# Graph network kernel: the transposed layout of the masked picks, one bias product, and six and five gathered tiles in turn

### What does this kernel compute?

```python
w = jax.nn.relu(edgefeats @ fnet_w1 + fnet_b1) @ fnet_w2 + fnet_b2
W = w.reshape(-1, nc, nc)                    # 16 x 16 for each edge
...
for _ in range(NREPEATS):                    # 2
    xj = hx[edge_src]
    m = jnp.einsum('ei,eio->eo', xj, W)
    agg = jax.ops.segment_sum(m, edge_dst, num_segments=n_nodes)
    agg = agg * inv_deg[:, None]
    hx = _gru_cell(agg, hx, gru_w_ih, gru_w_hh, gru_b_ih, gru_b_hh)
```

### What does the change do?

- `picked` is laid out features first, then the 13 candidates. The mask product still runs through the candidates in the order of PSUM, so its neighbouring results are now written 52 bytes apart; the sum over the 13 now reads neighbours, where before it read 64 bytes apart. The bytes and the number of elements are the same.
- The chunks gather 6 and 5 tiles in turn, so every second chunk has 9 tiles to pick and not 8. That needs a fifth pick bank; it takes the bank in which ScalarE showed the window to VectorE, and the window now stands behind the results in the slot bank.
- The window sums of `x` for the bias go to a column range of their own for each tile, in sums of 420 columns (360 before). One bias product of 84 columns replaces four of 24 or 18. The ranges that nobody writes are set to zero once a round.
- ScalarE copies the messages of the last chunk before it copies the next window.

```diff
-POOL_T = (6, 6)
+POOL_T = (6, 5)
...
-        picked = carve(PE_MAX * FEAT * LOWS).rearrange("p (j b f) -> p j b f", f=FEAT, b=LOWS)
+        picked = carve(PE_MAX * FEAT * LOWS).rearrange("p (j f b) -> p j f b", f=FEAT, b=LOWS)
...
-        sums_sb = [carve(TW + XC) for s in range(2)]
+        sums_sb = [carve(TW + SLOTS) for s in range(2)]
...
-        sum_bank, window_bank, slot_bank, place_bank, pick_bank = *bank[0:4], bank[4:8]
+        sum_bank, slot_bank, place_bank, pick_bank = bank[0], bank[2], bank[3], bank[4:8] + bank[1:2]
+        window_shows = slot_bank[:, SPAN * 2:SPAN * 2 + SLOTS]
...
                             copy_sums(g, c, s)
+                            if later(c, 1):
+                                copy_msg(g, c - 1, 1 - s)
                             if within(c, 1):
                                 copy_window(g, c + 1, 1 - s)
-                            if later(c, 1):
-                                copy_msg(g, c - 1, 1 - s)
...
                     nc.vector.tensor_tensor(
-                        picked[:, j:j + m, :, :], pick_bank[j // 2][:, 0:m * LOWS * FEAT].rearrange("p (j b f) -> p j b f", j=m, f=FEAT),
+                        picked[:, j:j + m, :, :].rearrange("p j f b -> p j b f"), pick_bank[j // 2][:, 0:m * LOWS * FEAT].rearrange("p (j b f) -> p j b f", j=m, f=FEAT),
...
-                nc.vector.tensor_reduce(xsrc[r][:, POOL_T[s]:CH, :], picked[:, 0:mine, :, :].rearrange("p j b f -> p j f b"), AX.X, ALU.add).then_inc(xsrc_ready, 1)
+                nc.vector.tensor_reduce(xsrc[r][:, POOL_T[s]:CH, :], picked[:, 0:mine, :, :], AX.X, ALU.add).then_inc(xsrc_ready, 1)
...
+                    nc.vector.memset(sum_bank[:, TW:TW + SLOTS], 0.0)
...
-                    q, at = j % 4, TW + j // 4 * WIN
+                    q, at = j % 4, TW + j * WIN
...
                 for r in range(4):
-                    mm(slot_bank[r * 32:(r + 1) * 32, 0:SLOTS], w2q[:, r, :], part[:, r, :], start=True, stop=False,
+                    mm(slot_bank[r * 32:(r + 1) * 32, 0:SLOTS], w2q[:, r, :], part[:, r, :], start=True, stop=(r > 0),
                        tile_position=(0, 32 * r), skip_group_check=True)
-                for q in range(4):
-                    mine = len(range(q, CH, 4))
-                    to = slot_bank[q * 32:(q + 1) * 32, 0:SLOTS].rearrange("p (j n) -> p j n", n=WIN)[:, q:CH:4, :]
-                    last = mm(to, b2_rows[:, q, :], sums_sb[s][:, TW:TW + mine * WIN].rearrange("p (j n) -> p j n", n=WIN),
-                              start=False, stop=True, tile_position=(0, 32 * q), skip_group_check=True)
-                last.then_inc(slotted, 1)
+                mm(slot_bank[0:32, 0:SLOTS], b2_rows[:, :], sums_sb[s][:, TW:TW + SLOTS], start=False, stop=True,
+                   tile_position=(0, 0), skip_group_check=True).then_inc(slotted, 1)
```

More of the change, by code:

```diff
@@ L41 @@
 TW = CH * QW
-XC = -(-CH // 4) * WIN
 XW = CH * WIN * FEAT
@@ L148, in gnn_kernel @@
         w2q = sb("w2q", [P, 4, HIDDEN])
-        b2_rows = sb("b2_rows", [P, 4, HIDDEN])
+        b2_rows = sb("b2_rows", [P, HIDDEN])
         fold = sb("fold", [P, FEAT])
@@ L319, in _ @@
                      (slot_matrix, slot_in), (turned[:, :], xg_in), (gw1_blocks, gw1_in), (keys[:, :], keys_in),
-                     (gw2_blocks[:, :], gw2_in), (b2_rows[:, :, :], b2_four), (w2q[:, :, :], w2_four), (fold[:, :], fold_in),
+                     (gw2_blocks[:, :], gw2_in), (b2_rows[:, :], b2_four), (w2q[:, :, :], w2_four), (fold[:, :], fold_in),
                      (wih[:, :], wih_t),
@@ L471, in copy_window @@
                 act.wait_ge(window_copied, c + (1 + g * CHUNKS))
-                nc.scalar.activation(window_bank[:, 0:SLOTS], window[s], ACT.Copy).then_inc(window_shown, 1)
+                nc.scalar.activation(window_shows, window[s], ACT.Copy).then_inc(window_shown, 1)
             def copy_sums(g, c, s):
@@ L477, in copy_sums @@
                     act.wait_ge(slotted, c + (g * CHUNKS - 1))
-                nc.scalar.activation(sums_sb[s], sum_bank[:, 0:TW + XC], ACT.Copy).then_inc(sums_copied, 1)
+                nc.scalar.activation(sums_sb[s], sum_bank[:, 0:TW + SLOTS], ACT.Copy).then_inc(sums_copied, 1)
             def copy_msg(g, c, s):
@@ L743, in widen @@
                     xsrc[r][:, 0:CH, :].rearrange("p j (o i) -> p j o i", o=1).to_broadcast([P, CH, WIN, FEAT]),
-                    window_bank[:, 0:SLOTS].rearrange("p (j n o) -> p j n o", n=WIN, o=1).to_broadcast([P, CH, WIN, FEAT]),
+                    window_shows.rearrange("p (j n o) -> p j n o", n=WIN, o=1).to_broadcast([P, CH, WIN, FEAT]),
                     ALU.mult).then_inc(xwin_ready, 1)
@@ L1190 @@
     w2_four[:, :, :, 0:FEAT] = flat("L1_gnn_fnet_w2", (HIDDEN, 4, 4, FEAT)).transpose(1, 0, 2, 3)
-    b2_four = np.zeros((4, 32, 4, 32), np.float32)
+    b2_four = np.zeros((4, 32, 32), np.float32)
     fold = np.zeros((4, 32, FEAT), np.float32)
     for q in range(4):
-        b2_four[q, 0:FEAT, q, 0:FEAT] = flat("L1_gnn_fnet_b2", (FEAT, FEAT))
+        b2_four[q, 0:FEAT, 0:FEAT] = flat("L1_gnn_fnet_b2", (FEAT, FEAT))
         fold[q, 0:FEAT, :] = np.eye(FEAT)
@@ L1211 @@
         "w2": flat("L1_gnn_fnet_w2", (HIDDEN, FEAT * FEAT)), "b2": flat("L1_gnn_fnet_b2", (1, FEAT * FEAT)),
-        "w2_four": w2_four.reshape(P, 4, HIDDEN), "b2_four": b2_four.reshape(P, 4, 32), "fold": fold.reshape(P, FEAT),
+        "w2_four": w2_four.reshape(P, 4, HIDDEN), "b2_four": b2_four.reshape(P, 32), "fold": fold.reshape(P, FEAT),
         "wih_t": turned("L1_gnn_gru_w_ih", (GATES, FEAT)), "whh": diagonal(turned("L1_gnn_gru_w_hh", (GATES, FEAT)), GROUP),
```

### What does the profiler show before the change?

The page is one execution under the profiler, slowest core; times in us unless marked ns, Lnnn a source line. Parts: engine busy times, 40 slices in busy tenths (PEclk is TensorE's granted clock), DMA queues, the critical chain, the costliest instruction groups (busy, mean ns, idle before and its releaser), DMA issues.

```text
span 1312.9 us, 66741 instructions
## 1 busy us (share of the span) xinstructions
PE 1066.6 (81%) x26926; PEld 949.2 (72%) x26927; DVE 1187.6 (90%) x1958; ACT 302.4 (23%) x878; POOL 670.1 (51%) x700
## 2 busy tenths in 40 slices
PE   2888888675898888888888885798999989989974
PEld 1556655574787877777877775587888888888874
DVE  8899999635999999999999994899999999999993
ACT  0767767300111111111111111111111111111111
POOL 0000000001777777777777750677777777777740
PEclk9999999786899999999999995899999999999995
DMA  2222222202233222322233210232322332322310
GB/s 65 76 93 90 86 93 90 87 16 77 54 70 68 66 66 66 66 66 67 68 70 67 72 39 24 67 81 62 78 66 68 80 66 66 78 70 66 78 17 8
DMA packets 76077, 87.16 MB, mean 66 GB/s; under 512 B 18439, under 2 KB 60512, under 8 KB 76000
## 3 DMA queue, kind: packets, MB, share of 16 engines
q1 hardware_dynamic: 53728, 80.28, 20.3%
q0 software_dynamic: 22272, 5.75, 5.6%
HBM read 71.35 MB, written 14.60 MB: 65 GB/s over the span
## 4 chain that ended last, share of the span: by engine, by line
DVE 35%; PE 23%; issue 12%; DVEq 5%; ACT 0%
PE psum L1017 12%; DVE arena L720 11%; DVE arena L715 9%; DVE arena L741 8%; PE psum L1034 4%; PE psum L1039 2%; PE psum L1158 2%; DVE arena L687 2%; DVEq L667 1%; PE psum L1049 1%; DVE arena L679 1%; DVEq L715 1%; DVE arena L732 1%; DVE arena L674 1%; DVE arena L693 1%
## 5 line engine op out<-in xcount | busy, mean ns | idle before, releaser
L428 POOL DMA_INDIRECT arena<-table_dram,arena x696 | 669.9, 962 | 597.2 <-DVE arena L679 369.5
L1017 PE MATMUL psum<-rings,arena 128*128 128x208 bf16 (+1 forms) x5568 | 511.3, 253 | 7.4 <-DVE arena L687 5.8
L1017 PEld LDWEIGHTS psum<-rings,arena 128*128 128x128 bf16 x5568 | 482.9, 99 | 22.1 <-issue 10.0
L720 DVE TENSOR_REDUCE arena<-arena 128x128 f32<-128x1664 f32 x116 | 346.4, 2986 | 4.0
L715 DVE TENSOR_TENSOR arena<-psum,arena 128x416 f32<-128x416 f32 x464 | 242.0, 578 | 12.0 <-PE psum L1017 8.0
L1034 PE MATMUL psum<-arena 128*32 128x24 f32 x12992 | 172.4, 193 | 82.0 <-DVE arena L741 70.4
L1034 PEld LDWEIGHTS psum<-arena 128*32 128x32 f32 x12992 | 145.2, 110 | 107.3 <-issue 94.5
L741 DVE TENSOR_TENSOR arena<-arena,psum 128x1344 f32<-128x1344 f32 x116 | 178.2, 1536 | 0.1
L456 ACT ACTIVATE arena<-psum 128x416 f32 x272 | 146.9, 540 | 63.0 <-ACT arena L456 39.9
L478 ACT ACTIVATE arena<-psum 128x360 f32<-128x360 f32 x116 | 54.8, 472 | 354.0 <-PE psum L1039 354.0
L490 ACT ACTIVATE arena<-psum 84x16 f32<-84x16 f32 x116 | 21.1, 181 | 430.0 <-PE psum L1063 430.0
(11 more groups left out here) (151 smaller groups left out, 782.0 us busy)
## 6 DMA issues: line engine op xcount, KB each, us to landing
arena<-keys_dram SPq DMA_DIRECT2D x116, 256.0 KB, 3.5
arena<-hidden_dram SPq DMA_DIRECT2D x116, 224.0 KB
hidden_dram<-fresh SPq DMA_DIRECT2D x68, 192.0 KB, 1.9
arena<-table_dram,arena POOLq DMA_INDIRECT x696
edges_sb<-in_edge_t SPq DMA_DIRECT2D x68, 78.0 KB
table_dram<-rings SPq DMA_DIRECT2D x4, 200.0 KB, 1.9
fresh<-in_dst SPq DMA_DIRECT2D x1, 408.0 KB
gidx<-in_src SPq DMA_DIRECT2D x1, 408.0 KB
```

What stands on the lines that cost most here:

```text
L428: pool.indirect_dma_start(out=xsrc[r][:, j, :], out_offset=None, in_=rows[ph], in_offset=bass.IndirectOffsetOnAxis(ap=idx[r][:, j:j + 1], ...
L720: nc.vector.tensor_reduce(xsrc[r][:, POOL_T[s]:CH, :], picked[:, 0:mine, :, :].rearrange("p j b f -> p j f b"), AX.X, ALU.add).then_inc(xs ...
L1017: last = mm(pick_bank[j // 2][:, at:at + (t1 - t0) * FEAT], key_hot[s][:, a * EC + j * P:a * EC + (j + 1) * P], parts[:, k, t0:t1, :], sta ...
```

### How fast was the old version?

| what | value |
|---|---|
| median of 3 runs | 1316.35 us (1314.72 to 1318.42) |
| profiled execution: time, span | 1314.73 us, 1312.9 us |
| VectorE busy | 1187.6 us (90%) |
| TensorE busy (matmul) | 1066.6 us (81%) |
| GpSimd busy | 670.1 us (51%) |
| ScalarE busy | 302.4 us (23%) |
| mean granted TensorE clock | 0.943 |

### What was expected?

VectorE bounds before; with the change TensorE was to bound: 1316 - 70 (waits) + 31 (more picks) - 6 = 1271 us, taken as 1268 us for smaller VectorE waits; 8 times in 10 between 1245 and 1302 us.

### Faster or slower?

The edit cost 2.0% of the run time.

The changed kernel takes 1343.34 us (median of 4 runs, 1342.03 to 1346.88) against 1317.38 us for the kernel before, timed in the same sitting: ratio 1.0199, interval 1.0167 to 1.0232. It is slower by 26 us. The forecast was 1268 us.

A forecast was written before the change was run, and what follows sets the result against it.

The forecast's parts named there:

- Who bounds the kernel before: Message rounds: VectorE sets the pace, 7.64 us a chunk; GpSimd close at 7.4 us, TensorE idles only 0.6 us of it.
- The sum over neighbours: VectorE's sum over the candidates: 1664 elements read as neighbours take 1.9 us, 1.1 us less a chunk.
- The writes of the product taken as free: VectorE's mask product: its stepped writes cost nothing, so VectorE needs some 0.8 us less and gets ahead of TensorE.
- The ninth tile: Every second chunk: 31 us more TensorE picks while its 70.4 us of waits go; VectorE gives back about 0.3 us.
- The way to the other side: Product's 52-byte writes cost 0.7 ns an element, VectorE stays the bound, 35 us more make 1350 us; slower 0.19.
- the single bias product: One bias product on TensorE in place of several gives back a few us, 6 us in the forecast's sum.

### Why was the prediction wrong?

**The main cause.** The change took 1.1 us a chunk from VectorE's sum and put almost all of it back into VectorE's product, so the engine that set the pace stayed the same, and the ninth tile in every second chunk then came on top of it. The product of two tiles rose from 578 to 887 ns because it now writes SBUF every 52 bytes. With the ninth tile taken out of the change the kernel took 1313.5 us, with it 1343.3 us, so that tile costs 30 us; all the rest of the change together is worth 0.4% in the other direction (ratio 0.9964 to the kernel before).

| layout of the product | 6 and 6 gathered tiles | 6 and 5 gathered tiles | the ninth tile |
|---|---|---|---|
| writes SBUF every 52 bytes (as changed) | 1313.5 us | 1343.3 us | +30 us |
| reads PSUM every 64 bytes, writes neighbours | 1280.8 us | 1258.1 us | -23 us |

**Who bounds the kernel before: right.** VectorE was said to be without gaps and TensorE and GpSimd close behind. GpSimd was closer than the 7.4 us a chunk that it was given. In the second round its gathers follow each other without a pause, and from one chunk's to the next's it takes 7.64 us, as long as VectorE's chunk (an index wait of 0.30 us is no more than the gap between any two gathers):

```profile
1012.44 0.94 POOL L428 DMA_INDIRECT arena<-table_dram,arena  x1 [0.30 <-DVE arena L679]
...
1020.08 0.95 POOL L428 DMA_INDIRECT arena<-table_dram,arena  x1 [0.30 <-DVE arena L679]
```

With the product at 582 ns and the sum at 1886 ns, the bound moved to TensorE (66% of the chain that ended last) with the ninth tile, and to GpSimd (26%, and 67.5 us of waits for gathered rows) without it.

**The sum over neighbours: right.** 1.9 us was forecast for 1664 elements from 1.04 ns an element and 0.15 us fixed; it measured 1886 ns, and 2103 ns for 1872 elements, which is 217 / 208 = 1.04 ns an element. The one row that the prediction gave for this, 571 ns for 400 elements, can't be split into the two by itself.

**The writes of the product taken as free: the step that failed.** The prediction let VectorE get ahead of TensorE on the condition that the product's stepped writes were free. The profile before had shown what a 64-byte step costs a VectorE read of SBUF: 2986 ns for the sum over 1664 elements, which take 1886 ns as neighbours. None of the rows it rested on had stepped writes of single elements, and the prediction took them as free without a row for it. They cost (887 - 578) / 416 = 0.74 ns an element by the single instruction, or 3.09 - 2.06 = 1.03 us for the four of a chunk, against 1.10 us gained in the sum. The four took, in the timeline before:

```profile
1021.10 2.06 DVE L715 TENSOR_TENSOR arena<-psum,arena 128x416 f32<-128x416 f32 x4
```

That the step in SBUF is the cause, and not the ninth tile or the banks, is shown from two sides. With the new layout alone in the kernel before, with eight tiles and the old banks, the product took 886 ns. With the whole change kept and only the order within the product turned, it took 582 ns, and the kernel 1258.1 us. The Trainium skill, "SBUF — State Buffer", section "Door 1: The DMA port swizzle", says that SBUF is accessed in 16-byte lines and that each access that crosses to a new line pays a penalty. The trace agrees for reads and, as it turned out, for writes: 64 and 52 bytes are both beyond a line.

**The ninth tile: a wrong sign by way of the wrong bound.** It was counted as 31 us of TensorE work against 70 us of waits that would vanish. The work came, with 27.1 us more busy time in the picks (538.4 against 511.3 us). The waits stayed (69.2 us, from 70.4 us), since VectorE did not get ahead. What counts with VectorE as the bound is VectorE's own share: per ninth tile 2103 - 1886 = 217 ns in the sum, about 0.4 us in the product (five in 3.49 us, four in 3.09 us) and 0.03 to 0.06 us in the keys (53.1 and 54.7 us for the 58 chunks of each kind here, 51.5 and 54.9 us with the old layout put back), 0.65 to 0.68 us in all, and 58 times that is 37 to 39 us. The prediction had this share at 0.3 us a chunk on average, against 0.33 to 0.34 us here. VectorE's busy time is in fact 35.0 us higher with the ninth tile than without (1216.0 against 1181.0 us), and the time 30 us. What TensorE had more to do and GpSimd less lay off the path.

**The way to the other side: right in mechanism, near in size.** The prediction named it (a write every 52 bytes costs what the read did) with 1350 us; 1343.3 us were measured. It was given a chance of 0.19, too little for a cost that the same trace shows for the same memory in the other direction. The range, 1245 to 1302 us, held only one of the two cases.

**The rest.** The prediction took 6 us off for the single bias product. The change without layout and ninth tile was not run. The layout alone gave 0.9911 of before, the layout with bias product, slot bank and copy order 0.9964: these parts gained nothing that could be seen, and with VectorE as the bound they seem to cost. The second round took 432.8 us from its first sum to its last in both traces, and the first 458.7 and 460.7 us, but the ends of the two rounds took 5 us longer with these parts in. In the change with the old layout put back, ninth tile included, the ends are also 5 us longer than in the kernel before. Which of the three parts does it was not tested, nor what the bias product is worth where TensorE is the bound.

### What carries over to other kernels?

A transposition of data between two VectorE instructions was paid in this kernel wherever SBUF was accessed in steps. Moved from the read of one to the write of the other it cost about the same; moved to the read of PSUM it cost nothing. Before work is shifted onto an engine, find out by measurement that it has room, since the same shift was worth +30 us and -23 us in two kernels that differ by one access order. And a forecast with two cases that hang on one unmeasured cost should price that cost by the nearest row of the profile, here the read with the same kind of step.

### What did the runs show of the hardware?

- VectorE reading PSUM at 64-byte steps ran at the rate of neighbours: 582 ns against 578 ns for 416 elements. In SBUF such a step cost (2986 - 1886) / 1664 = 0.66 ns an element in a read, and a 52-byte step 0.74 ns an element in a write (887 against 578 ns for 416).
- Small instructions on VectorE take longer beside a gather of GpSimd, and they then end when the gather ends. The copy of the gather indices took 348 ns on average before, when GpSimd was gathering almost without a pause, and 160 ns for the chunks of six in the changed kernel, where GpSimd often waited for just these indices. The small compare behind the widening went the other way, from 241 to 364 ns. It started 0.08 us before a gather's end in the kernel before, and starts 0.47 us before it in the changed one (medians of the second round). One copy of the kernel before and one compare of the changed kernel, each below its gather and above the instruction that comes next:

```profile
1026.32 1.09 POOL L428 DMA_INDIRECT arena<-table_dram,arena  x1 [0.30 <-issue]
1027.04 0.36 DVE L679 COPY arena<-gidx 128x6 int32 x1
1027.11 1.53 DVE L741 TENSOR_TENSOR arena<-arena,psum 128x1344 f32<-128x1344 f32 x1
```

```profile
1043.93 0.94 POOL L428 DMA_INDIRECT arena<-table_dram,arena  x1 [0.30 <-issue]
1044.40 0.49 DVE L732 TENSOR_SCALAR arena<-iota,slot_node 84x64 f32<-84x64 f32 x1
1044.56 3.49 DVE L715 TENSOR_TENSOR arena<-psum,arena 128x416 f32<-128x416 f32 x5
```

The copy ends at 1027.40 us and its gather at 1027.41, the compare at 1044.89 and its gather at 1044.87. In the timeline of the two rounds 93 copies of the kernel before that started beside a gather took over 0.2 us, and 69 such compares of the changed kernel over 0.3 us; every one of them ends within 0.03 us of its gather. The instruction behind did not start later for it, 0.07 to 0.08 us after the start of the copy and 0.16 us after that of the compare in either kernel, so these durations are no time on the path. The Trainium skill, "SBUF — State Buffer", section "Who interferes with whom", says that copies and tensor-scalar operations of VectorE can hold a pair of ports that they share with GpSimd, and that the one that comes second then waits. The common ends agree with that; no run here takes the gathers away to isolate it.
